# Attention weighing with two of four key tiles in fp32 on TensorE

**Trace summary.** One profiled execution on the slowest core, in us unless ns is written; L12 is line 12 of the kernel. 1 busy time (PEld: TensorE's weight loads), 2 busy tenths in 40 slices (PEclk: granted clock), 3 DMA queues, 4 the chain that ended last, 5 costly groups with the idle time before them and its releaser, 6 DMA issues.

```text
span 278.8 us, 5420 instructions; the slowest of 8 cores (273.2 to 278.8 us)
## 1 busy us (share of the span) xinstructions
PE 213.7 (77%) x2126; PEld 138.9 (50%) x2126; DVE 212.5 (76%) x401; ACT 155.9 (56%) x248; POOL 138.4 (50%) x164
## 2 busy tenths in 40 slices
PE   5501239987377768799999975589999999987984
PEld 2101226533133235476776643455789977554651
DVE  0749963599988999887699889978697554683673
ACT  0384563854425899964897695716635745332210
POOL 0002881866700445785487779920288966203030
PEclk9999999999869986775799997589999999999999
DMA  5999998100069722113123228655000000000004
GB/s 141 299 330 284 298 287 312 40 1 0 0 153 286 242 75 79 50 51 135 18 96 117 78 77 254 275 180 201 1 2 2 2 0 2 2 0 0 2 0 152
DMA packets 12380, 31.55 MB, mean 113 GB/s; under 512 B 5186, under 2 KB 5314, under 8 KB 11716
## 3 DMA queue, kind: packets, MB, share of 16 engines
q1 hardware_dynamic: 11008, 31.07, 35.1%
q10 hardware_dynamic: 1348, 0.14, 0.4%
HBM read 30.14 MB, written 1.05 MB: 112 GB/s over the span
## 4 chain that ended last, share of the span: by engine, by line
PE 37%; DVE 25%; ACT 7%; issue 3%; DVEq 0%; ACTq 0%
PE a_psO L1098 8%; DVE a_nm L1588 6%; DVE a_lo L1592 6%; PE a_psM L1098 4%; PE a_psM L1010 3%; PE a_psM L1124 2%; PE a_psS L1037 2%; ACT a_pt L1341 2%; DVE a_raw L1612 2%; PE a_psC L1098 2%; PE a_psC L1065 1%; DVE a_pt L1641 1%; DVE wq_late_lo L1621 1%; PE a_psO L1050 1%; PE a_psS L1109 1%
## 5 line engine op out<-in xcount | busy, mean ns | idle before, releaser
L1516 POOL TENSOR_TENSOR a_lo<-a_pt 128x512 f16<-128x512 f32 x34 | 39.1, 1160 | 35.0 <-ACT a_pt L1341 34.9
L1341 ACT ACTIVATE a_pt<-a_psS 128x512 f32<-128x512 f32 x64 | 36.8, 590 | 15.5 <-PE a_psS L1037 15.3
L1588 DVE TENSOR_REDUCE a_nm<-a_psM 128x1 f16<-128x512 f32 x60 | 39.8, 685 | 6.7 <-PE a_psM L1010 6.3
L1037 PE MATMUL a_psS<-a_st 97*128 97x512 f16 x64 | 28.7, 448 | 6.4 <-ACT a_pt L1341 6.1
L1050 PE MATMUL a_psO<-heads,a_pt 128*128 128x33 f16 x256 | 27.4, 187 | 6.2 <-DVE xt L1600 6.2
L1050 PEld LDWEIGHTS a_psO<-heads,a_pt 128*128 128x128 bf16 x256 | 23.2, 103 | 12.1 <-issue 9.3
L1010 PE MATMUL a_psM<-a_st 96*128 96x512 f16 x60 | 25.8, 442 | 2.0 <-DVE a_nm L1588 2.0
L1051 PE MATMUL a_psO<-heads,a_pt 128*128 128x32 f16 x256 | 26.5, 183 | 0.0
L1052 PE MATMUL a_psO<-heads,a_lo 128*128 128x33 f16 x256 | 26.5, 183 | 0.0
L1592 DVE TENSOR_TENSOR a_lo<-a_pt 128x512 f16<-128x512 f32 x30 | 26.0, 884 | 0.0
L1051 PEld LDWEIGHTS a_psO<-heads,a_pt 128*128 128x128 bf16 x256 | 22.5, 103 | 6.8 <-issue 3.6
(11 more groups left out here) (302 smaller groups left out, 690.4 us busy)
## 6 DMA issues: line engine op xcount, KB each, us to landing
p_raw_q<-wqT SPq DMA_DIRECT2D x8, 512.0 KB, 24.8
a_raw<-woT SPq DMA_DIRECT2D x8, 512.0 KB, 3.4
xt<-x SPq DMA_DIRECT2D x4, 512.0 KB, 8.6
Wo<-wo_nat SPq DMA_DIRECT2D x4, 512.0 KB, 26.2
a_raw<-wq SPq DMA_DIRECT2D x4, 512.0 KB, 7.3
a_pt<-wout SPq DMA_DIRECT2D x4, 512.0 KB, 5.4
a_raw<-wout SPq DMA_DIRECT2D x3, 512.0 KB, 9.6
p_nat_k<-wk_nat SPq DMA_DIRECT2D x1, 1024.0 KB, 13.1
```

The costliest lines, as they stand in the source:

```text
L1037: pe.matmul(psS[step % 2][:], st[0:97, g % ST_RING, 0, c * P:(c + 1) * P], st[0:97, g % ST_RING, 1 + pr, :], start=True, stop=True).then_i ...
L1341: act.activation(pt[:, h % 3, c, :], psS[step % 2][:], ACT.Exp).then_inc(s_free, 1)
L1516: ins = pool.tensor_tensor(lo[:, h % 3, c, :], pt[:, h % 3, c, :], pt_hi[h % 3][:, c, :], ALU.subtract)
L1588: dve.tensor_reduce(nm[:, g % 2, t, pr:pr + 1], bank_of(w)[0][:], AX.X, ALU.max, negate=True).then_inc(m_free, 1)
```

**Starting point.**

| | before |
|---|---|
| median of 3 runs | 281.08 us (280.19 to 285.36) |
| profiled execution | 280.6 us |
| span of its slowest core, on which the profile is | 278.8 us |
| busy: TensorE matmul, VectorE, ScalarE, GpSimd | 213.7, 212.5, 155.9, 138.4 us |
| subtractions into `lo` (512 columns): VectorE, GpSimd | 30 of 884 ns, 34 of 1160 ns |
| weighing matmuls (L1050, L1051, L1052) | 256 of each |
| exponentials on ScalarE (L1341) | 64 of 590 ns |

**Computes.**

```
scores = einsum('bgrqd,bgkd->bgrqk', qg, k) * scale     # 32 heads of 32, 8 key groups, 512 keys
attn = softmax(scores, axis=-1)
out = einsum('bgrqk,bgkd->bgrqd', attn, v)
x = x + bitlinear(out, Wo)
```

**Modification.** Key tiles 1 and 3 are no longer split: V of these tiles is kept as fp32 (`Vx`), and one fp32 matmul with the fp32 exponentials as weights replaces three 16-bit ones. Key tiles 0 and 2 stay split; their low parts are made by GpSimd alone for pairs 0 to 12 and by VectorE for pairs 13 to 15.

```diff
+EXACT = (1, 3)
+PARTED = tuple(t for t in range(NT) if t not in EXACT)
...
-def dve_chunks(h):
-    return 2 if h % 2 == 1 and h < HP * KC // (2 * KC - 2) or h == HP - 4 else 1
-
-def low_of(h):
-    n = NT if h >= LOW_ALONE else dve_chunks(h)
-    return tuple(range(n)), tuple(range(n, NT))
...
 def weigh(h, t):
                 g = h // PAIRS
                 if t == 0:
-                    pe.wait_ge(lo_dve, h + 1)
-                    pe.wait_ge(lo_pool, min(h + 1, LOW_ALONE))
+                    pe.wait_ge(s_free, NT * (h + 1))
+                    if h < LOW_ALONE:
+                        pe.wait_ge(lo_pool, h + 1)
+                    else:
+                        pe.wait_ge(lo_dve, h - LOW_ALONE + 1)
                     ring_wait(pe, o_free, h, 2)
                 q = slice(t * P, (t + 1) * P)
                 bank = O[h % 2]
                 for c in range(NT):
-                    pe.matmul(bank[:, t, :], pt_hi[h % 3][:, c, q], Vs[:, c, g, 0:DH + 1], start=(c == 0), stop=False)
-                    pe.matmul(bank[:, t, 0:DH], pt_hi[h % 3][:, c, q], Vs[:, c, g, DH + 1:], start=False, stop=False)
-                    mm = pe.matmul(bank[:, t, :], lo[:, h % 3, c, q], Vs[:, c, g, 0:DH + 1], start=False, stop=(c == NT - 1))
+                    if c in EXACT:
+                        mm = pe.matmul(bank[:, t, :], pt[:, h % 3, c, q], Vx[:, EXACT.index(c), g, :], start=(c == 0), stop=(c == NT - 1))
+                    else:
+                        i = PARTED.index(c)
+                        pe.matmul(bank[:, t, :], pt_hi[h % 3][:, c, q], Vs[:, i, g, 0:DH + 1], start=(c == 0), stop=False)
+                        pe.matmul(bank[:, t, 0:DH], pt_hi[h % 3][:, c, q], Vs[:, i, g, DH + 1:], start=False, stop=False)
+                        mm = pe.matmul(bank[:, t, :], lo[:, h % 3, i, q], Vs[:, i, g, 0:DH + 1], start=False, stop=(c == NT - 1))
...
 (GpSimd, each step)
-                if c in low_of(h)[1]:
+                if c in PARTED and h < LOW_ALONE:
...
 (VectorE, each step)
-                if 1 <= h <= LOW_ALONE and c < dve_chunks(h - 1):
-                    low(h - 1, c)
-                if step > NT * LOW_ALONE:
+                if step > NT * LOW_ALONE and (step - 1) % NT in PARTED:
                     low(*divmod(step - 1, NT))
...
-            low(HP - 1, NT - 1)
```

More of the change, by code:

```diff
@@ L155, in sem @@
             return ctx.enter_context(nc.semaphore("p_" + name))
-        xt, wm, wr, cst, headsK, headsQ, Vs, id16 = (keep[n] for n in ("xt", "wm", "wr", "cst", "headsK", "headsQ", "Vs", "id16"))
+        xt, wm, wr, cst, headsK, headsQ, Vs, Vx, id16 = (keep[n] for n in ("xt", "wm", "wr", "cst", "headsK", "headsQ", "Vs", "Vx", "id16"))
         id32, wsum_o, pos_o = keep["id32"], keep["wsum_o"], keep["pos_o"]
@@ L379, in values_high @@
                 act.wait_ge(kv_full, t + 1)
-                act.activation(Vs[:, t, :, 0:DH], psA[:, t, KV:2 * KV].rearrange("p (g d) -> p g d", g=G), ACT.Copy,
+                own = Vs[:, PARTED.index(t), :, 0:DH] if t in PARTED else Vx[:, EXACT.index(t), :, 0:DH]
+                act.activation(own, psA[:, t, KV:2 * KV].rearrange("p (g d) -> p g d", g=G), ACT.Copy,
                                scale=sx[:, t:t + 1]).then_inc(v_hi, 1)
@@ L540, in _ @@
             dve.memset(Vs[:, :, :, DH:DH + 1], 1.0)
+            dve.memset(Vx[:, :, :, DH:DH + 1], 1.0)
             dve.wait_ge(ident_in, 16)
@@ L611, in turn_keys @@
                 turn(psA[:, t, 0:KV], KV, sx_k[:, t:t + 1], t, 0, t * KV).then_inc(cos_k, 1)
-                dve.scalar_tensor_tensor(Vs[:, t, :, DH + 1:], psA[:, t, KV:2 * KV].rearrange("p (g d) -> p g d", g=G),
-                                         sx[:, t:t + 1], Vs[:, t, :, 0:DH], ALU.mult, ALU.subtract).then_inc(kv_free, 1)
+                if t in PARTED:
+                    i = PARTED.index(t)
+                    dve.scalar_tensor_tensor(Vs[:, i, :, DH + 1:], psA[:, t, KV:2 * KV].rearrange("p (g d) -> p g d", g=G),
+                                             sx[:, t:t + 1], Vs[:, i, :, 0:DH], ALU.mult, ALU.subtract).then_inc(kv_free, 1)
             stats(0)
@@ L750, in cols @@
             return [p.rearrange("p (k n) -> p k n", k=k) for p in parts[name]]
-        xt, Wo, wr, cst, headsK, headsQ, Vs, id16 = (keep[n] for n in ("xt", "Wo", "wr", "cst", "headsK", "headsQ", "Vs", "id16"))
+        xt, Wo, wr, cst, headsK, headsQ, Vs, Vx, id16 = (keep[n] for n in ("xt", "Wo", "wr", "cst", "headsK", "headsQ", "Vs", "Vx", "id16"))
         kB, vB, ctx_kv = keep["kB"], keep["vB"], keep["ctx_kv"]
@@ L1513, in _ @@
                     clear_context()
-                if c in low_of(h)[1]:
+                if c in PARTED and h < LOW_ALONE:
                     pool.wait_ge(s_free, step + 1)
-                    ins = pool.tensor_tensor(lo[:, h % 3, c, :], pt[:, h % 3, c, :], pt_hi[h % 3][:, c, :], ALU.subtract)
-                    if c == low_of(h)[1][-1]:
+                    ins = pool.tensor_tensor(lo[:, h % 3, PARTED.index(c), :], pt[:, h % 3, c, :], pt_hi[h % 3][:, c, :], ALU.subtract)
+                    if c == PARTED[-1]:
                         ins.then_inc(lo_pool, 1)
@@ L1591, in low @@
                 dve.wait_ge(s_free, NT * h + c + 1)
-                ins = dve.tensor_tensor(lo[:, h % 3, c, :], pt[:, h % 3, c, :], pt_hi[h % 3][:, c, :], ALU.subtract)
-                if c == low_of(h)[0][-1]:
+                ins = dve.tensor_tensor(lo[:, h % 3, PARTED.index(c), :], pt[:, h % 3, c, :], pt_hi[h % 3][:, c, :], ALU.subtract)
+                if c == PARTED[-1]:
                     ins.then_inc(lo_dve, 1)
@@ L1827, in sb @@
             return ctx.enter_context(nc.sbuf_tensor(name, shape, dt))
-        sizes = (NT * G * 3 * DH, QT * H * 3 * DH, NT * G * (2 * DH + 1))
+        sizes = (NT * G * 3 * DH, QT * H * 3 * DH, len(PARTED) * G * (2 * DH + 1))
         heads = sb("heads", [P, sum(sizes)], F16)
@@ L1848, in build @@
             "headsQ": heads[:, ends[0]:ends[1]].rearrange("p (t h c) -> p t h c", t=QT, h=H),
-            "Vs": heads[:, ends[1]:ends[2]].rearrange("p (t g c) -> p t g c", t=NT, g=G),
+            "Vs": heads[:, ends[1]:ends[2]].rearrange("p (t g c) -> p t g c", t=len(PARTED), g=G),
+            "Vx": sb("Vx", [P, len(EXACT), G, DH + 1], F32),
         }
```

**Estimate beforehand.** The prediction took TensorE and VectorE as both close to their limit in the attention loop of 64 steps. Its terms were 11 - 3 + 3 - 2 = +9 us, so 290 us, range 281 to 301 us.

**Effect.** The edit cost 20.3% of the run time.

The kernel after took 337.27 us (median of 4 runs, 336.74 to 337.85) beside 281.49 us for the kernel before. The ratio is 1.203, with a 95% interval of 1.197 to 1.209: slower by 20%, some 56 us. In some executions the cores of one die run at a lower granted clock and end later; medians here are of all executions, ratios and intervals of those without that. The profiled execution has a span of 334.9 us on its slowest core, against 278.8 us. All eight cores agree: spans of 331.6 to 334.9 us, and a mean granted clock of 0.764 to 0.780, where it was 0.907 to 0.925 before.

What follows compares the result with a forecast made beforehand.

Steps and rivals of the forecast that it cites:

- VectorE's relief: Attention loop: 24 of VectorE's 30 subtractions go, 21 us; the idle time this opens meets about 9 of TensorE's added 20 us.
- The price of the fp32 weighing: Weighing on TensorE: 0.23 us per fp32 matmul, a query tile from 0.30 to 0.61 us, 20 us added at full clock.
- What of it lies on the path: The other 36 steps, 116 to 166 us: 11 us added on TensorE, of which about 3 us of idle time is taken up.
- The clock: Attention loop: 3 us more where the clock is at half, some 2 us back if a denser TensorE keeps its clock up.
- The rival: Clock stays full as TensorE no longer waits, some 8 us back; VectorE's 21 us shorten the rest: 274 us; faster by over 2%: 0.10.

**Why the prediction was wrong.**

The forecast was 290 us, within 281 to 301; the kernel took 337.3 us. The direction was right, the size was not: what the forecast added up accounts for 6 to 7 of the 56 us.

**The main cause.** The kernel is slower because TensorE ran at half clock (0.50, 1.2 GHz) from 102 us to the end of the attention loop at 239 us. The fp32 matmuls are 33 columns wide, and most of their time is not the columns but loading weights: at full clock one takes 0.23 us, and one of 256 columns 0.43 us. With that work the clock didn't come back once it had fallen, although TensorE was never idle from then on. Three runs show it. With the fp32 matmuls replaced by 16-bit ones of the same length but 512 columns wide, the clock was back for most of the loop and the kernel took 286.7 us. With 16-bit matmuls of 33 columns and weights 127 wide, which are as long as the fp32 ones, it took 335.4 us at half clock. With fp32 matmuls 256 columns wide the clock was at full from 106 us on and the kernel took 306.9 us, though these matmuls take almost twice as long. About 6 to 7 of the 56 us are the work itself, some 50 us are what half clock costs.

**VectorE's relief (21 us of subtractions less, whose idle time was to swallow 9 of the 20 us added to TensorE): right in its amount, overrated in its worth.** 24 subtractions went. With the fp32 weighing but all the subtractions still made, the kernel took 337.1 us, so the relief did nothing in the kernel after. With the relief but cheap 16-bit matmuls the kernel took 280.1 us, as before: on its slowest core TensorE was at half clock from 116 to 146 us (mean clock 0.868), and it ended at 275.7 us; the cores with a clock of 0.929 ended at 263 to 264 us.

**The price of the fp32 weighing (0.23 us instead of 0.075 us for three 16-bit matmuls, a query tile from 0.30 to 0.61 us, 20 us in all at full clock): right.** In the kernel after an fp32 matmul takes 0.23 us at full clock, half a query tile 0.30 us. The reason given, weight loading rather than columns, was right too: 256 columns take 0.43 us, not eight times as much as 33. The Trainium skill, "TensorE: Matmul & The Clock Gate", section "Weight-path perf modes — Fast Weight Load (FWL) and DoubleRow", says that the quick weight load is on only for 128 weights that aren't fp32. The runs agree on both sides: 0.03 us at half clock for a 16-bit matmul with weights 128 wide, 0.102 us with 127, and 0.21 us for each of the two instructions of an fp32 one.

**What of it lies on the path (11 us, less 3 us of idle time): near what was measured, but not measured alone.** As dense 16-bit work the same TensorE time made the kernel 6 to 7 us slower; its clock was 0.938 to 0.981 by core, above the 0.907 to 0.925 before, so a part of the price is hidden in that.

**The clock (3 us more for a stretch at half clock, 2 us given back as a denser TensorE may keep its clock up): this step failed.** It took "busy" for what the clock follows, and it priced half clock only for 116 to 136 us. In the kernel before the clock came back from half each time while TensorE was busy. Near 136 us it did so with TensorE busy 10.00 of 10 us and its time going into matmuls of 512 columns, quickly loaded ones of 33 and one fp32 matmul of 64 columns a step. The change swapped a part of this work for slow loads, and the clock stayed at half for over 130 us, in which every instruction of TensorE, not the new ones alone, took up to twice as long: a scores matmul of 512 columns takes 0.41 us from its start to the next one's, where it takes 0.22 us at full clock.

The forecast also put the low clock from 116 to 136 us down to waiting alone. On its slowest core the clock fell to half near 126 us with TensorE busy 2.00 of each 2 us since 118 us. Just ahead of that it had run sixteen fp32 instructions of one column (from 122.08 us on). On the five cores on which the clock was up when these began, it fell within 0.2 us of their end; core 1, for one:

```profile
119.78 1.93 PE L1262 MATMUL a_psC<-wsum_o,ones 128*128 128x1 f32 x16
```

```profile
118.00:120.00 2.00, 2.00 (x38) 1.63 (x38) 1.97 (x5) 2.00 (x4) 1.81 (x6) 1.00 0.46 179
120.00:122.00 2.00, 2.00 (x18) 1.80 (x18) 2.00 (x2) 0.99 (x2) 2.00 (x2) 0.92 0.05 13
122.00:124.00 2.00, 2.00 (x22) 1.22 (x21) 1.93 (x8) 1.47 (x3) 2.00 (x3) 0.50 0.42 76
```

No run takes these sixteen away, so that they brought the clock down is not shown; but the trace of before held slow loads for few columns, a busy TensorE and a falling clock side by side.

The Trainium skill ("TensorE: Matmul & The Clock Gate", "What's actually happening") says that the gate is set by how busy the engine has been. By busy time as the profile counts it, the windows of 10.00 us of 10 at 0.50 contradict that rule, and the measurement decides: of the kernels here with TensorE about as busy, those whose added work was only 512 or 256 columns wide had the clock at full for most or all of the loop; those with slow loads for 33 columns, in fp32 or 16-bit, had it at half throughout, even with one more matmul of 512 columns in each step.

**The rival (the clock stays at full since TensorE no longer waits, 274 us)** had the right quantity in view and the wrong sign. After 102 us TensorE indeed never waited again in the loop, and the clock stayed at half.

**What to carry to other kernels.**

Price a matmul with few columns by its weight load, and check that the load is the quick one: 16-bit and exactly 128 wide here. Where the clock has been at half in the kernel before, ask of a change not only how long its instructions are but whether they stream columns or load weights, since a loop bound by TensorE can lose nearly a factor of two on all of its work (0.22 to 0.41 us for a matmul of 512 columns here); a busy TensorE is no sign that the clock will be up. And before work is moved to TensorE to relieve another engine, try the relief alone: here it was worth nothing even for free.

**What the runs showed of the hardware.**

- A matmul with 16-bit weights 127 wide costs 0.102 us at half clock, with weights 128 wide 0.03 us: one column less makes it 3.5 times as dear.
- TensorE can be busy without a gap and be kept at half clock for over 130 us; beside wide fp32 matmuls, 0.43 us each at full clock, the clock stayed at 1.00 or came back to it; beside narrow ones of 0.23 us it did neither.
- Half clock with a busy TensorE also occurs without the added slow loads: with the relief alone, where the loop's only fp32 matmuls are those that stood there before the change, it lasted from 116 to 146 us at 10.00 of 10 us busy, and then ended. Why it lasted that long is open.
- One more 512-column matmul in each step beside the narrow fp32 ones wasn't enough to raise the clock. How much would be, and what exactly the chip counts, these runs leave open.
- In a loop of mixed work the clock's fall differs by core: with the relief alone, cores of one run ended between 263.2 us (clock 0.929) and 275.7 us (0.868).
